# A graph kernel's first sage pass: own products from encoder-folded weights instead of encoded node blocks

## The chip, the cores and the metric

The program runs on one core of one Trainium2 chip. The metric is the device time in microseconds of one execution. Three executions of the kernel before took 4183.44, 4172.39 and 4171.36 us; the median is 4172.39 us.

## The reference

Four graph layers work one after the other on 6250 nodes of 128 features, over 100,000 edges sorted by their target. Only the last, a stack of four sage layers between an encoder and a decoder, is touched:

```python
def _sage(z, src, dst, Wl, bl, Wr, n_nodes):
    msg = z[src]
    agg = segment_sum(msg, dst)
    mean = agg / maximum(cnt, 1.0)
    return mean @ Wl.T + bl + z @ Wr.T
...
z = x @ enc_W.T + enc_b
z = relu(_bn(_sage(z, src, dst, Wl0, bl0, Wr0, n), g0, b0))
z = relu(_bn(_sage(z, src, dst, Wl1, bl1, Wr1, n), g1, b1))
z = relu(_bn(_sage(z, src, dst, Wl2, bl2, Wr2, n), g2, b2))
z = _sage(z, src, dst, Wl3, bl3, Wr3, n)
z = z @ dec_W.T + dec_b
```

x has 128 columns, z has 128 behind the encoder, 256 behind each of the first three layers and 128 behind the fourth. In the first layer z is the encoded x, so its own term is (x enc_W^T + enc_b) Wr0^T. Everything is in fp32; the tables of messages are kept as three bf16 parts whose sum is the fp32 value.

## The kernel before

Nodes lie along the free axis in regions of 6400 columns (x, ra, rb, rc, rd, re), features on the 128 partitions. 49 blocks of 128 nodes make up all nodes. There are six engines in the rows: PE (matmul), PEld (its weight loads), DVE, ACT, POOL (GpSimd) and SP, whose queue issues most DMAs.

Ahead of the first sage layer, norm_product_phase normalises x, multiplies it by the encoder and stores the encoded rows, split into three bf16 parts, as the table table_sage in memory. Its SP queue issues the 13 loads of the sage weights first; PE waits for all of them ahead of the first product, in multiply(0). Then x is stored to memory (x_kept), since later passes use its region, and sage_pass is called for the first time. It is called four times in all (k = 0 to 3), and each call gathers all messages and adds each block's own term:

- SP streams 147 dense steps (3 stretches of columns times 49 blocks): for each a slice of the counts matrix `dense` (L1739) and 128 rows of the table (L1740), into a ring of four slots. The issue for step n waits until PE has finished step n-4 (`stepped`). The second step's issue also waits until the first has landed.
- GpSimd gathers table rows of the remaining, "cold" edges by indirect DMA (L1753), four tiles a group, into a ring of four groups.
- PE walks over the cold groups, 52 of them in the passes k = 0 and 3: two or three dense steps (L1812: three bf16 parts times three matmuls of 512, 512 and 128 columns), then the own term of one block (L1796), then, in the first pass only, the encode of the next block (L1785), then the group's edge sums (L1846, 12 matmuls of up to 82 columns).
- ACT makes the block that the own term reads (z_block, a piece of rb). In the first pass it takes the encode's result from PSUM, adds enc_b and writes it (L1767); in the others it applies batchnorm's scale and shift and relu to the source (L1771).
- DVE makes one-hot matrices (L1871), evicts the edge sums (L1883, L1890), evicts the own term with its bias (L1900, L1903) and, three times, the dense sums (L1918, L1927).

The own term of the pass k = 0 has one source (the encoded block) and two outputs (rd, re): two fp32 matmuls of 128x128 columns. That of k = 3 has two sources (rd, re) and one output (ra): two matmuls of the same size. k = 1 and 2 have two of each, and twice the table's width. Each fp32 matmul stands in the trace as two records.

In the first pass's entry PE also multiplies the last layer's weights by the decoder (decode_weights, L1820 and L1821), DVE copies the products back (keep_decoded, L1941 to L1943) and PE waits for that (`decoded`) ahead of its first dense step. Every pass is closed by a barrier of all engines, and sage_phase, which multiplies the gathered means of the first layer by Wl0, follows.

Of the kernel before, what the change touches and what calls it, by code (L numbers as in the profile page):

```python
# [21 lines left out]
ALU = mybir.AluOpType  # L22
ACT = mybir.ActivationFunctionType
# [5 lines left out]
P = 128  # L29
# [245 lines left out]
def cols(region, start, width):  # L275
    return region[:, bass.ds(start, width)]
# [1390 lines left out]

def sage_pass(nc, gathers, name, table, width, hot_tiles, supers, idx, rel, iota_half, bases, room, aggs, own, inv_count, stats=None, decode=None):

# [26 lines left out]
    with Scope(nc, name) as s:  # L1696
# [11 lines left out]
        else:  # L1708
# [4 lines left out]
                                    for a, b in ((0, 1), (1, 1 + len(own["sources"]))))  # L1713
            assert ring_words + cold_groups * G // 2 <= REGION - (1 + len(own["sources"])) * P
        sums = s.ps("sums", [P, 2, 512])
        own_ps = s.ps("own", [P, 512])
        encoded_ps = s.ps("encoded", [P, 512]) if own["enc"] is not None else None
        dense_ps = s.ps("dense", [P, A * bank_cols])
# [3 lines left out]
        stepped, dense_kept, dense_added = (s.sem(n) for n in ("stepped", "dense_kept", "dense_added"))  # L1722
        z_encoded, z_made, own_summed, own_added = (s.sem("z_encoded"), s.sem("z_made"), s.sem("own_summed"),
                                                    s.sem("own_added"))
        own_tick = s.sem("own_tick")
# [31 lines left out]
        @block.scalar  # L1757
        def _(act):
            def make_z(i):

                if i > 0:
                    act.wait_ge(own_summed, i)
                    act.sem_inc(own_tick, 1)
                for k, source in enumerate(own["sources"]):
                    if own["enc"] is not None:
                        act.wait_ge(z_encoded, i + 1)
                        ins = nc.scalar.activation(z_block[:, k, :], encoded_ps[:, 0:P], ACT.Identity,  # L1767
                                                   bias=own["enc"][1])
                    else:
                        scale, shift = own["params"][k]  # L1770
                        ins = nc.scalar.activation(z_block[:, k, :], cols(source, i * P, P), ACT.Relu,  # L1771
                                                   bias=shift, scale=scale)
                ins.then_inc(z_made, 1)

            for j in range(cold_groups):
                for i in own_in[j]:
                    make_z(i)

        @block.tensor
        def _(pe):  # L1780
            def encode(i):

                if i > 0:
                    pe.wait_ge(z_made, i)
                nc.tensor.matmul(encoded_ps[:, 0:P], own["enc"][0], cols(own["sources"][0], i * P, P),  # L1785
                                 start=True, stop=True).then_inc(z_encoded, 1)

            def own_term(i):

                if i > 0:  # L1790
                    pe.wait_ge(own_added, i)
                pe.wait_ge(z_made, i + 1)
                K = len(own["sources"])
                for m in range(len(own["outs"])):
                    for k in range(K):
                        ins = nc.tensor.matmul(own_ps[:, m * P:(m + 1) * P], own["wr"][k][:, m * P:(m + 1) * P],  # L1796
                                               z_block[:, k, :], start=(k == 0), stop=(k == K - 1))
                ins.then_inc(own_summed, 1)
# [18 lines left out]
            def decode_weights():  # L1817
                wl, wr, dec, bias = decode[0:4]
                for j, (weights, k) in enumerate(((wl, 0), (wl, 1), (wr, 0), (wr, 1))):
                    nc.tensor.matmul(own_ps[:, j * P:(j + 1) * P], weights[:, k, :], dec, start=True, stop=True)  # L1820
                nc.tensor.matmul(encoded_ps[:, 0:1], dec, bias, start=True, stop=True).then_inc(decode_summed, 1)  # L1821

            if decode is not None:
                decode_weights()
                pe.wait_ge(decoded, 1)
            if own["enc"] is not None:
                encode(0)
            for j in range(cold_groups):
                h, r = j % RING, j % 2
                for n in steps_in[j]:  # L1830
                    dense_step(n)
                for i in own_in[j]:
                    own_term(i)
                    if own["enc"] is not None and i + 1 < BLOCKS:
                        encode(i + 1)
# [12 lines left out]
                ins.then_inc(summed, 1)  # L1848

        @block.vector  # L1850
        def _(dve):
# [41 lines left out]
            def add_own(i):  # L1893

                dve.wait_ge(own_summed, i + 1)
                M = len(own["outs"])
                for m, out in enumerate(own["outs"]):
                    into, found = cols(out, i * P, P), own_ps[:, m * P:(m + 1) * P]
                    if fresh:
                        ins = nc.vector.tensor_scalar(into, found, own["bias"][:, m:m + 1], None, ALU.add)  # L1900
                    else:
                        after_last_add(m)
                        ins = nc.vector.scalar_tensor_tensor(into, found, own["bias"][:, m:m + 1], into, ALU.add, ALU.add)  # L1903
# [34 lines left out]
            def keep_decoded():  # L1938
# [3 lines left out]
                nc.vector.tensor_copy(wr[:].rearrange("p k m -> p (k m)"), own_ps[:, 2 * P:4 * P])  # L1942
                nc.vector.tensor_tensor(out_b, encoded_ps[:, 0:1], dec_b, ALU.add).then_inc(decoded, 1)  # L1943

            nc.vector.tensor_copy(rel_half, rel[:, hot_groups * G:TILES]).then_inc(halved, 1)
            if decode is not None:
                keep_decoded()
            dve.wait_ge(halved, 1)
            starts = []
# [931 lines left out]
def gnn_kernel(nc, inp, out):  # L2881
# [3 lines left out]
    with sbuf:  # L2885
# [215 lines left out]
        with ExitStack() as st:  # L3101
            def w(name, shape, dt=F32):
# [7 lines left out]
            wl = [first_w[0]] + [w(f"wl{k}", [P, 2, P if k == 3 else H]) for k in range(1, 4)]  # L3110
            wr = [first_w[1]] + [w(f"wr{k}", [P, 2, P if k == 3 else H]) for k in range(1, 4)]
            flat = "p k m -> p (k m)"
            loads = Loads(nc, "sage", [(vec[:], inp["a_vec"]), (enc[:], inp["a_enc"]), (dec[:], inp["a_dec"]),
                                       (enc_b[:], inp["a_enc_b"].broadcast_to([P, P])),
                                       (iota_half[:], inp["wide_iota"][:, 0:WIN])]
                       + [(wl[k][:].rearrange(flat), inp[f"a_wl{k}"]) for k in range(4)]
                       + [(wr[k][:].rearrange(flat), inp[f"a_wr{k}"]) for k in range(4)])
            decoded_b = w("decoded_b", [P, 1])

            t3 = dram("table_sage0", (NP, PARTS * P), BF16)  # L3120
# [8 lines left out]

            sources, params, encoder, tab = [X], None, (enc[:], vec[:, 0:1]), t3  # L3130
            for k, (aggs, outs) in enumerate([([A], [D, E]), ([A, B], [A, B]), ([D, E], [D, E]), ([A], [A])]):
# [8 lines left out]
                own = dict(sources=sources, params=params, enc=encoder, wr=[wr[k][:, j, :] for j in range(K)],  # L3140
                           outs=outs, bias=inp_cols(vec, k, 0) if k < 3 else decoded_b[:])
                if len(aggs) == 2:
                    hot_tiles, supers = HOT_TILES, [(dense[0], u * SUPER_COLS, SUPER_COLS, u * SUPER_COLS) for u in range(SUPERS)]
                else:
# [12 lines left out]
                if k < 3:  # L3157
# [3 lines left out]
                    params = [(scale[:, m:m + 1], shift[:, m:m + 1]) for m in range(2)]  # L3161
                    sources, encoder = outs, None
            restore.await_all()
# [9 lines left out]
def host_layout(inputs):  # L3173
# [22 lines left out]
    o = {}  # L3196
# [63 lines left out]
    p = "L3_gnn_"  # L3260
    o["a_enc"], o["a_dec"] = g[p + "enc_W"].T, g[p + "dec_W"].T
    for k in range(4):
# [33 lines left out]
```

## Time and profile before

| | us |
|---|---|
| median of three runs | 4172.39 |
| profiled execution, its span | 4172.0 |
| entry of the first sage pass (2523.0 to 2534.8) | 11.8 |
| first to last own product, first sage pass | 266.86 |
| first to last own product, fourth sage pass | 259.11 |
| PE busy over the span | 3215.5 (77%) |
| GpSimd busy | 2748.1 (66%) |
| DVE busy | 2329.2 (56%) |
| ACT busy | 1233.7 (30%) |

The span is the time from the first to the last instruction of the one execution that was profiled. Busy times of matmuls overlap one another, since a matmul starts while the one ahead of it drains: what a matmul costs its engine is read from the distance between starts. A wait is put down to what released it last. The granted clock is that of TensorE as a share of 2.4 GHz (0.50 is 1.2 GHz).

### The profile page before, as it was taken

How to read it: one execution, taken by the hardware profiler on the slowest of the kernel's cores; microseconds unless marked ns; L12 is line 12 of the kernel's file. 1: busy time of each engine (PE TensorE's matmuls, PEld its weight loads, DVE VectorE, ACT ScalarE, POOL GpSimd, SP SyncE). 2: the span in 40 equal slices, each digit the busy share in tenths (PEclk: the TensorE clock that was granted, in tenths of full speed). 3: DMA queues.
4: the chain of work that ended last, by engine and by line, in shares of the span. 5: the costliest groups of instructions: out<-in, count | busy, mean ns of one | idle time of the engine just before them, and what ended most of it. 6: DMA issues, size and time to landing. Idle time of an engine off the chain costs nothing. (4 is left out here: it accounts for less than half of the span.)

```text
span 4172.0 us, 70128 instructions
## 1 busy us (share of the span) xinstructions
PE 3215.5 (77%) x23509; PEld 2308.5 (55%) x23621; DVE 2329.2 (56%) x7502; ACT 1233.7 (30%) x2805; POOL 2748.1 (66%) x2731
## 2 busy tenths in 40 slices
PE   2687777788777888764544457997999889997997
PEld 1576666676656566533332234564666666675554
DVE  5677777788755677666667772226233433234223
ACT  1333334344515455444322250002111031112112
POOL 1777777777725677547747756663777667775774
PEclk8799999999988999885555568998999989998998
DMA  5432444656764555313343548982999769996996
GB/s 179 115 78 68 98 96 94 129 107 123 127 163 110 130 135 136 96 37 80 81 94 82 102 92 270 281 271 86 298 306 301 254 225 304 306 302 205 296 292 187
DMA packets 522638, 702.42 MB, mean 168 GB/s; under 512 B 70731, under 2 KB 415858, under 8 KB 521382
## 3 DMA queue, kind: packets, MB, share of 16 engines
q1 hardware_dynamic: 414630, 435.93, 38.2%
q0 software_dynamic: 107648, 261.94, 22.5%
q8 instruction: 196, 3.21, 0.3%
q14 instruction: 164, 1.34, 0.1%
HBM read 579.08 MB, written 118.51 MB: 167 GB/s over the span
## 5 line engine op out<-in xcount | busy, mean ns | idle before, releaser
L1753 POOL DMA_INDIRECT pass_rows<-table_sage,src_idx x1040 | 995.5, 957 | 365.1 <-issue 296.4
L1164 POOL DMA_INDIRECT pass_rows<-table_tensor,src_idx x784 | 810.8, 1034 | 259.8 <-issue 231.8
L1812 PE MATMUL pass_dense_ps<-x 128*128 128x512 f16 x3528 | 602.7, 327 | 30.4 <-DMA x<-table_sage 28.5
L2737 POOL DMA_INDIRECT sort_rows<-table_sort,slot_idx x392 | 395.5, 1009 | 170.3 <-issue 117.6
L1812 PE MATMUL pass_dense_ps<-rb 128*128 128x512 f16 x2646 | 467.5, 332 | 30.8 <-DMA rb<-table_sage 26.8
L1812 PEld LDWEIGHTS pass_dense_ps<-x 128*128 128x128 bf16 x3528 | 335.2, 98 | 243.0 <-DMA x<-table_sage 30.4
L1399 POOL DMA_INDIRECT pass_rows<-table_gate,src_idx x314 | 327.4, 1043 | 170.0 <-issue 89.3
L1247 PE MATMUL pass_sums_ps<-pass_hot,pass_prod_a 128*128 128x128 f32 x1568 | 236.3, 298 | 185.5 <-DVE ra L1264 168.3
L1812 PEld LDWEIGHTS pass_dense_ps<-rb 128*128 128x128 bf16 x2646 | 229.2, 98 | 237.2 <-DMA rb<-table_sage 33.9
L1883 DVE TENSOR_TENSOR pass_scaled_sums<-pass_sums_ps,rc 128x52 f32<-128x52 f32 (+16 forms) x316 | 56.9, 221 | 516.6 <-PE pass_sums_ps L1846 479.5
L1247 PEld LDWEIGHTS pass_sums_ps<-pass_hot,pass_prod_a 128*128 128x128 f32 x1568 | 210.0, 207 | 230.2 <-DVE ra L1264 175.2
L1181 ACT ACTIVATE pass_hidden<-pass_hidden_ps 100x512 f32<-100x512 f32 x198 | 118.2, 597 | 603.8 <-PE pass_hidden_ps L1214 603.7
L1493 PE MATMUL pass_dense_ps<-pass_weighted,rd 128*128 128x512 f32 (+1 forms) x588 | 238.1, 553 | 70.7 <-DVE pass_weighted L1584 70.6
L1883 DVE TENSOR_TENSOR rb<-pass_sums_ps,rc 128x66 f32<-128x66 f32 (+10 forms) x104 | 24.1, 232 | 402.5 <-PE pass_sums_ps L1846 399.9
L2652 PE MATMUL sort_counts_ps<-sort_hot_key,sort_hot_low 128*128 128x512 bf16 (+4 forms) x323 | 137.1, 559 | 121.0 <-DVE sort_hot_key L2631 88.1
L1051 DVE TENSOR_TENSOR pass_y_ea<-pass_rows,rd 128x384 f32<-128x384 f32 x196 | 108.8, 555 | 216.4 <-DMA pass_rows<-table_tensor,src_idx 213.6
L1247 PE MATMUL pass_sums_ps<-pass_hot,rd 128*128 128x128 f32 x1568 | 225.9, 291 | 0.0
L1224 PE MATMUL pass_weight_ps<-fc,pass_hidden 100*128 100x128 f32 x1576 | 220.2, 285 | 0.0
L1846 PE MATMUL pass_sums_ps<-pass_hot,pass_rows 128*128 128x62 bf16 (+15 forms) x5040 | 199.1, 193 | 24.0 <-issue 14.0
L1493 PEld LDWEIGHTS pass_dense_ps<-pass_weighted,rd 128*128 128x128 f32 x588 | 119.0, 213 | 167.3 <-issue 87.5
L1846 PEld LDWEIGHTS pass_sums_ps<-pass_hot,pass_rows 128*128 128x128 bf16 x5040 | 189.8, 97 | 38.2 <-issue 29.7
L1224 PEld LDWEIGHTS pass_weight_ps<-fc,pass_hidden 100*128 100x128 f32 x1576 | 204.8, 201 | 10.7 <-issue 1.9
(388 smaller groups left out, 6422.4 us busy)
## 6 DMA issues: line engine op xcount, KB each, us to landing
rb<-dense SPq DMA_DIRECT2D x196, 288.0 KB, 3.6
x<-dense SPq DMA_DIRECT2D x294, 192.0 KB
x<-table_sage SPq DMA_DIRECT2D x294, 192.0 KB
dense<-re SPq DMA_DIRECT2D x10, 3136.0 KB, 23.8
rb<-dense SPq DMA_DIRECT2D x98, 309.5 KB, 3.7
pass_counts<-dense SPq DMA_DIRECT2D x147, 192.0 KB
rb<-table_sage SPq DMA_DIRECT2D x294, 96.0 KB, 4.2
dense<-x SPq DMA_DIRECT2D x6, 3136.0 KB, 26.4
```

Source lines behind the costliest of these rows:

```text
L1051: return self.nc.vector.tensor_tensor(out, a, b, ALU.mult)
L1164: nc.gpsimd.indirect_dma_start(rows[:, h, t, :], None, table, bass.IndirectOffsetOnAxis(ap=idx[:, at:at + 1], axis=0)).then_inc(gathered[h ...
L1181: nc.scalar.activation(hidden[:, q % 2, :], hidden_ps[0:HID, :], ACT.Silu, scale=1.0 / math.sqrt(BASIS)).then_inc(hidden_made, 1)
L1224: ins = nc.tensor.matmul(weight_ps[:, r, t * P:(t + 1) * P], hidden[:, r, t * P:(t + 1) * P], extra["w_fc2"], start=True, stop=True)
L1247: ins = nc.tensor.matmul(sums[:, r, a * WIN:(a + 1) * WIN], prod[:, r, t, :], hot[:, r, t, :], start=(t == 0), stop=(t == GROUP_TILES - 1))
L1399: nc.gpsimd.indirect_dma_start(rows[:, h, t, :], None, table, bass.IndirectOffsetOnAxis(ap=idx[:, at:at + 1], axis=0)).then_inc(gathered[h ...
L1493: ins = nc.tensor.matmul(dense_ps[:, at:to], messages[:, k, 0:P], weighted[:, n % 2, at:to], start=(b == 0), stop=(b == BLOCKS - 1))
L1753: nc.gpsimd.indirect_dma_start(rows[:, h, t, :], None, table, bass.IndirectOffsetOnAxis(ap=idx[:, at:at + 1], axis=0)).then_inc(gathered[h ...
L1812: ins = nc.tensor.matmul(dense_ps[:, a * bank_cols + at:a * bank_cols + to], table_ring[:, k, from_table:from_table + P], counts_ring[:, k ...
L1846: ins = nc.tensor.matmul(sums[:, r, a * P:a * P + reach], rows[:, h, t, at:at + P], hot[:, r, t, 0:reach], start=(t == 0 and part == 0), s ...
L2652: ins = self.nc.tensor.matmul(self.counts[:, at:at + wide], self.hot_low[:, (t // G) % 2, t % G, :], self.hot_key[r][:, at:at + wide], sta ...
L2737: nc.gpsimd.indirect_dma_start(rows[:, b, j, :], None, table, bass.IndirectOffsetOnAxis(ap=slot_idx[:, at:at + 1], axis=0)).then_inc(gathe ...
```

## The change

The encoder is multiplied into the own weights once, in the pass's entry: fold_encoder makes enc_W^T Wr0^T (one matmul with 256 columns, from a copy of the encoder with its rows on the partitions, `enc_rows`, loaded anew) and Wr0 enc_b (two matmuls with one column). keep_folded, on DVE, copies the product over Wr0 and adds the bias bl0. The own products then read x directly, with the folded weights; encode and make_z are gone from the first pass. PE waits for both hand-overs (`decoded`, `weights_folded`) ahead of its first dense step. The PSUM bank of the encodes is used by the fold.

```diff
-        encoded_ps = s.ps("encoded", [P, 512]) if own["enc"] is not None else None
+        width_of_outs = len(own["outs"]) * P
+        folded_ps = s.ps("folded", [P, 512]) if fold is not None else None
+        bias = own["bias"] if fold is None else fold[2]
...
-                    if own["enc"] is not None:
-                        act.wait_ge(z_encoded, i + 1)
-                        ins = nc.scalar.activation(z_block[:, k, :], encoded_ps[:, 0:P], ACT.Identity,
-                                                   bias=own["enc"][1])
-                    else:
-                        scale, shift = own["params"][k]
-                        ins = nc.scalar.activation(z_block[:, k, :], cols(source, i * P, P), ACT.Relu,
-                                                   bias=shift, scale=scale)
+                    scale, shift = own["params"][k]
+                    ins = nc.scalar.activation(z_block[:, k, :], cols(source, i * P, P), ACT.Relu,
+                                               bias=shift, scale=scale)
...
-            for j in range(cold_groups):
+            for j in range(cold_groups if fold is None else 0):
...
-            def encode(i):
-
-                if i > 0:
-                    pe.wait_ge(z_made, i)
-                nc.tensor.matmul(encoded_ps[:, 0:P], own["enc"][0], cols(own["sources"][0], i * P, P),
-                                 start=True, stop=True).then_inc(z_encoded, 1)
-
             def own_term(i):
                 if i > 0:
                     pe.wait_ge(own_added, i)
-                pe.wait_ge(z_made, i + 1)
+                if fold is None:
+                    pe.wait_ge(z_made, i + 1)
                 K = len(own["sources"])
                 for m in range(len(own["outs"])):
                     for k in range(K):
+                        z = z_block[:, k, :] if fold is None else cols(own["sources"][k], i * P, P)
                         ins = nc.tensor.matmul(own_ps[:, m * P:(m + 1) * P], own["wr"][k][:, m * P:(m + 1) * P],
-                                               z_block[:, k, :], start=(k == 0), stop=(k == K - 1))
+                                               z, start=(k == 0), stop=(k == K - 1))
...
-                nc.tensor.matmul(encoded_ps[:, 0:1], dec, bias, start=True, stop=True).then_inc(decode_summed, 1)
+                nc.tensor.matmul(folded_ps[:, 0:1], dec, bias, start=True, stop=True).then_inc(decode_summed, 1)
+
+            def fold_encoder():
+
+                enc_rows, enc_bias, _ = fold
+                wr = own["wr"][0]
+                for m in range(len(own["outs"])):
+                    nc.tensor.matmul(folded_ps[:, 1 + m:2 + m], wr[:, m * P:(m + 1) * P], enc_bias, start=True, stop=True)
+                nc.tensor.matmul(folded_ps[:, P:P + width_of_outs], enc_rows, wr, start=True, stop=True).then_inc(encoder_folded, 1)
             if decode is not None:
                 decode_weights()
+            if fold is not None:
+                fold_encoder()
+                pe.wait_ge(weights_folded, 1)
+            if decode is not None:
                 pe.wait_ge(decoded, 1)
-            if own["enc"] is not None:
-                encode(0)
             for j in range(cold_groups):
                 h, r = j % RING, j % 2
                 for n in steps_in[j]:
                     dense_step(n)
                 for i in own_in[j]:
...
-                        ins = nc.vector.tensor_scalar(into, found, own["bias"][:, m:m + 1], None, ALU.add)
+                        ins = nc.vector.tensor_scalar(into, found, bias[:, m:m + 1], None, ALU.add)
...
+                if fold is not None:
+                    dve.wait_ge(encoder_folded, 1)
+                nc.vector.tensor_tensor(out_b, folded_ps[:, 0:1], dec_b, ALU.add).then_inc(decoded, 1)
+
+            def keep_folded():
+                _, _, folded_bias = fold
+                dve.wait_ge(encoder_folded, 1)
+                nc.vector.tensor_copy(own["wr"][0], folded_ps[:, P:P + width_of_outs])
+                nc.vector.tensor_tensor(folded_bias, folded_ps[:, 1:1 + len(own["outs"])], own["bias"], ALU.add).then_inc(weights_folded, 1)
+                dve.wait_ge(weights_folded, 1)
...
+            decoded_b, folded_b, enc_rows = w("decoded_b", [P, 1]), w("folded_b", [P, 2]), w("enc_rows", [P, P])
             flat = "p k m -> p (k m)"
             loads = Loads(nc, "sage", [(vec[:], inp["a_vec"]), (enc[:], inp["a_enc"]), (dec[:], inp["a_dec"]),
-                                       (enc_b[:], inp["a_enc_b"].broadcast_to([P, P])),
+                                       (enc_b[:], inp["a_enc_b"].broadcast_to([P, P])), (enc_rows[:], inp["a_enc_rows"]),
...
-                          decode=(wl[3], wr[3], dec, vec[:, 2:3], vec[:, 1:2], decoded_b[:]) if k == 0 else None)
+                          decode=(wl[3], wr[3], dec, vec[:, 2:3], vec[:, 1:2], decoded_b[:]) if k == 0 else None,
+                          fold=(enc_rows[:], vec[:, 0:1], folded_b[:]) if k == 0 else None)
```

On PE, in the entry of the first sage pass (own_ps, encoded_ps, folded_ps are PSUM tiles; sage_early holds the first layer's weights, the encoder and the decoder; rb the ring of dense steps), before:

```order
L1820 MATMUL pass_own_ps<-sage_early,sage_wl 128x128 x2
L1820 MATMUL pass_own_ps<-sage_early,sage_wr 128x128 x2
L1821 MATMUL pass_encoded_ps<-sage_avec,sage_early 128x1
L1785 MATMUL pass_encoded_ps<-x,sage_early 128x128
L1812 MATMUL pass_dense_ps<-rb 128x512 x2
```

and after:

```order
L1812 MATMUL pass_own_ps<-sage_early,sage_wl 128x128 x2
L1812 MATMUL pass_own_ps<-sage_early,sage_wr 128x128 x2
L1813 MATMUL pass_folded_ps<-sage_avec,sage_early 128x1
L1820 MATMUL pass_folded_ps<-sage_avec,sage_early 128x1 x2
L1821 MATMUL pass_folded_ps<-sage_early,sage_enc_rows 128x256
L1804 MATMUL pass_dense_ps<-rb 128x512 x2
```

The first block's encode has made room for two one-column products and one of 256 columns; the first dense step follows in both.

On PE, in the body, around the first own term, before:

```order
L1812 MATMUL pass_dense_ps<-rb 128x128
L1796 MATMUL pass_own_ps<-rb,sage_early 128x128 x2
L1785 MATMUL pass_encoded_ps<-x,sage_early 128x128
L1846 MATMUL pass_sums_ps<-pass_hot,pass_rows 128x62 x12
L1812 MATMUL pass_dense_ps<-rb 128x512 x2
```

and after:

```order
L1804 MATMUL pass_dense_ps<-rb 128x512 x2
L1804 MATMUL pass_dense_ps<-rb 128x128
L1788 MATMUL pass_own_ps<-x,sage_early 128x128 x2
L1846 MATMUL pass_sums_ps<-pass_hot,pass_rows 128x62 x12
L1804 MATMUL pass_dense_ps<-rb 128x512 x2
```

The own product reads x instead of the block in rb, and the encode between it and the edge sums is gone; so it is in the other 47 groups that had one.

On DVE, in the entry (sage_decoded_b and sage_folded_b are bias columns), before:

```order
L1941 COPY sage_wl<-pass_own_ps 128x256
L1942 COPY sage_wr<-pass_own_ps 128x256
L1943 TENSOR_TENSOR sage_decoded_b<-pass_encoded_ps,sage_avec 128x1
L1871 TENSOR_TENSOR pass_hot<-sage_iota_half,rb 128x4x62 x2
L1855 TENSOR_LOAD bases
```

and after:

```order
L1942 COPY sage_wr<-pass_own_ps 128x256
L1945 TENSOR_TENSOR sage_decoded_b<-pass_folded_ps,sage_avec 128x1
L1950 COPY sage_early<-pass_folded_ps 128x256
L1951 TENSOR_TENSOR sage_folded_b<-pass_folded_ps,sage_avec 128x2
L1871 TENSOR_TENSOR pass_hot<-sage_iota_half,rb 128x4x62 x2
```

A copy of 256 columns and a small add stand ahead of the first one-hots.

## Rows read from the trace of the kernel before

**Rows 1.** The page, busy tenths of PE and of the DMA engines in 40 slices.
```profile
PE   2687777788777888764544457997999889997997
...
DMA  5432444656764555313343548982999769996996
```

**Rows 2.** Stretches: busy us (count) of PE, PEld, DVE, ACT, POOL; clock, DMA, GB/s.
```profile
2523.00:2534.80 11.80, 3.06 (x12) 2.71 (x12) 1.74 (x6) 0.37 (x1) 8.68 (x9) 0.50 1.00 369
...
2547.06:2813.92 266.86, 263.81 (x2118) 162.36 (x2116) 70.48 (x244) 17.62 (x48) 177.65 (x188) 1.00 0.91 280
3865.42:4124.53 259.11, 253.99 (x2022) 151.32 (x2020) 62.44 (x196) 42.12 (x96) 187.01 (x195) 1.00 0.93 292
...
2823.50:2834.00 10.50, 9.11 (x16) 4.11 (x16) 5.19 (x10) 0.00 (x0) 0.00 (x0) 0.67 0.01 2
```

**Rows 3.** Waits, first sage pass, first to last own product: total us, times, longest.
```profile
POOL pass_rows L1753 <- PE pass_sums_ps L1846: 36.6, 39, 2.3
...
PEld pass_dense_ps L1812 <- DMA rb<-table_sage: 2.6, 4, 1.1
...
PE pass_dense_ps L1812 <- DMA rb<-table_sage: 1.2, 2, 0.7
```

**Rows 4.** Timeline of PE, first sage pass, last two groups: start us, us, instruction.
```profile
2808.05 0.62 PE L1796 MATMUL pass_own_ps<-rb,sage_early 128*128 128x128 f32 x4
2808.51 0.39 PE L1785 MATMUL pass_encoded_ps<-x,sage_early 128*128 128x128 f32 x2
2808.74 0.61 PE L1846 MATMUL pass_sums_ps<-pass_hot,pass_rows 128*128 128x82 bf16 x12
...
2813.92 0.63 PE L1796 MATMUL pass_own_ps<-rb,sage_early 128*128 128x128 f32 x4
2814.38 0.61 PE L1846 MATMUL pass_sums_ps<-pass_hot,pass_rows 128*128 128x82 bf16 x12
```

**Rows 5.** The same in the fourth sage pass (the sister), same two groups.
```profile
4118.72 0.62 PE L1796 MATMUL pass_own_ps<-rb,sage_wr 128*128 128x128 f32 x4
...
4124.52 0.63 PE L1796 MATMUL pass_own_ps<-rb,sage_wr 128*128 128x128 f32 x4
```

**Rows 6.** Waits, fourth sage pass, first to last own product.
```profile
POOL pass_rows L1753 <- PE pass_sums_ps L1846: 10.8, 15, 1.4
PEld pass_dense_ps L1812 <- DMA rb<-table_sage: 6.6, 12, 1.1
...
PE pass_dense_ps L1812 <- DMA rb<-table_sage: 3.0, 7, 0.7
```

**Rows 7.** Timeline of PE, fourth sage pass, a group without and one with a wait.
```profile
3908.05 0.66 PE L1796 MATMUL pass_own_ps<-rb,sage_wr 128*128 128x128 f32 x4
...
3913.36 0.66 PE L1796 MATMUL pass_own_ps<-rb,sage_wr 128*128 128x128 f32 x4
...
3918.06 1.65 PE L1812 MATMUL pass_dense_ps<-rb 128*128 128x512 f16 x9 [0.72 <-DMA rb<-table_sage]
3919.54 0.66 PE L1796 MATMUL pass_own_ps<-rb,sage_wr 128*128 128x128 f32 x4
```

**Rows 8.** Timeline, entry of the first sage pass.
```profile
2522.28 0.33 SPq L305 DMA_DIRECT2D x_kept<-x  x1
...
2524.90 0.43 PE L1821 MATMUL pass_encoded_ps<-sage_avec,sage_early 128*128 128x1 f32 x2
...
2525.36 0.42 DVE L1941 COPY sage_wl<-pass_own_ps 128x256 f32<-128x256 f32 x1 [2.04 <-PE pass_encoded_ps L1821]
...
2526.24 0.80 PE L1785 MATMUL pass_encoded_ps<-x,sage_early 128*128 128x128 f32 x2 [0.91 <-DVE sage_decoded_b L1943]
...
2534.89 1.57 PE L1812 MATMUL pass_dense_ps<-rb 128*128 128x512 f16 x4 [7.85 <-DMA rb<-table_sage]
```

**Rows 9.** Table phase ahead: GB/s in 40 slices of 2430 to 2523 us, and timeline rows.
```profile
GB/s 56 28 0 0 0 0 0 32 246 159 158 153 157 167 130 109 103 96 317 320 32 0 0 0 0 0 27 269 0 180 143 272 74 225 20 276 106 190 191 105
...
2478.65 3.10 PE L653 MATMUL tab_product_ps<-sage_early,x 128*128 128x128 f32 x14 [1.72 <-DMA sage_wr<-in_a_wr]
```

More of the change, by code:

```diff
@@ L1665, in width_of, with sage_pass @@
     return next(width for width, end in zip(WIDTHS, HOT_CUTS[1:]) if tile < end)
-def sage_pass(nc, gathers, name, table, width, hot_tiles, supers, idx, rel, iota_half, bases, room, aggs, own, inv_count, stats=None, decode=None):
+def sage_pass(nc, gathers, name, table, width, hot_tiles, supers, idx, rel, iota_half, bases, room, aggs, own, inv_count, stats=None, decode=None, fold=None):
     A, G = width // P, GROUP_TILES
@@ L1722, in sage_pass @@
         stepped, dense_kept, dense_added = (s.sem(n) for n in ("stepped", "dense_kept", "dense_added"))
-        z_encoded, z_made, own_summed, own_added = (s.sem("z_encoded"), s.sem("z_made"), s.sem("own_summed"),
-                                                    s.sem("own_added"))
+        z_made, own_summed, own_added = s.sem("z_made"), s.sem("own_summed"), s.sem("own_added")
+        encoder_folded, weights_folded = s.sem("encoder_folded"), s.sem("weights_folded")
         own_tick = s.sem("own_tick")
@@ L1833, in _ @@
                     own_term(i)
-                    if own["enc"] is not None and i + 1 < BLOCKS:
-                        encode(i + 1)
                 if j >= 2:
@@ L1899, in add_own @@
                     if fresh:
-                        ins = nc.vector.tensor_scalar(into, found, own["bias"][:, m:m + 1], None, ALU.add)
+                        ins = nc.vector.tensor_scalar(into, found, bias[:, m:m + 1], None, ALU.add)
                     else:
                         after_last_add(m)
-                        ins = nc.vector.scalar_tensor_tensor(into, found, own["bias"][:, m:m + 1], into, ALU.add, ALU.add)
+                        ins = nc.vector.scalar_tensor_tensor(into, found, bias[:, m:m + 1], into, ALU.add, ALU.add)
                 ins.then_inc(own_added, 1)
@@ L1942, in keep_decoded @@
                 nc.vector.tensor_copy(wr[:].rearrange("p k m -> p (k m)"), own_ps[:, 2 * P:4 * P])
-                nc.vector.tensor_tensor(out_b, encoded_ps[:, 0:1], dec_b, ALU.add).then_inc(decoded, 1)
+                if fold is not None:
[7 more added lines that the diff above has]
+                dve.wait_ge(weights_folded, 1)
             nc.vector.tensor_copy(rel_half, rel[:, hot_groups * G:TILES]).then_inc(halved, 1)
@@ L1947, in _ @@
                 keep_decoded()
+            if fold is not None:
+                keep_folded()
             dve.wait_ge(halved, 1)
@@ L3117, in gnn_kernel @@
                        + [(wr[k][:].rearrange(flat), inp[f"a_wr{k}"]) for k in range(4)])
-            decoded_b = w("decoded_b", [P, 1])
             t3 = dram("table_sage0", (NP, PARTS * P), BF16)
@@ L3127, in gnn_kernel @@
             keep.start()
-            sources, params, encoder, tab = [X], None, (enc[:], vec[:, 0:1]), t3
+            sources, params, tab = [X], None, t3
             for k, (aggs, outs) in enumerate([([A], [D, E]), ([A, B], [A, B]), ([D, E], [D, E]), ([A], [A])]):
@@ L3139, in gnn_kernel @@
                                       room, clear=[r[:] for r in aggs])
-                own = dict(sources=sources, params=params, enc=encoder, wr=[wr[k][:, j, :] for j in range(K)],
+                own = dict(sources=sources, params=params, wr=[wr[k][:, j, :] for j in range(K)],
                            outs=outs, bias=inp_cols(vec, k, 0) if k < 3 else decoded_b[:])
@@ L3161, in gnn_kernel @@
                     params = [(scale[:, m:m + 1], shift[:, m:m + 1]) for m in range(2)]
-                    sources, encoder = outs, None
+                    sources = outs
             restore.await_all()
@@ L3260, in host_layout @@
     p = "L3_gnn_"
-    o["a_enc"], o["a_dec"] = g[p + "enc_W"].T, g[p + "dec_W"].T
+    o["a_enc"], o["a_dec"], o["a_enc_rows"] = g[p + "enc_W"].T, g[p + "dec_W"].T, g[p + "enc_W"]
     for k in range(4):
```

## The prediction

> **What bounds the kernel now.** I read the slices of the span first. The changed pass lies in the 25th to 27th of 40; PE is at nine tenths or more in the two that it fills, and in most of those of its three later sisters, and the DMA engines are at eight or nine tenths beside it [rows 1]. So two resources are close to full there, and the average over the span says nothing on which of them is late. The table of stretches parts the pass: an entry from 2523.0 to 2534.8 us, at half clock, in which PE is busy for 3.06 of 11.80 us; then, between the first and the last own product, 266.86 us, PE is busy for 263.81 us at the full clock, with a DMA share of 0.91 and 280 GB/s [rows 2]. The waits of that stretch name what little is left: PE stood 1.2 us for table transfers, while GpSimd, which issues the gathers, waited 36.6 us for PE [rows 3]. PE is the bound of the body, the transfers are a close second, and what leaves PE's queue there leaves the span. ACT and its encoded blocks are on no path: nothing in the body waits for ACT.
>
> **What goes: 48 encodes in the body.** Each encode is one fp32 128x128 matmul, recorded as two; the 0.39 us shown for the pair overlaps its neighbours and overstates the cost [rows 4]. The price is a distance between starts: the encode starts at 2808.51 and the edge sums behind it at 2808.74, so it holds PE's queue for 0.23 us; the own product before it takes 0.46 us to the encode's start, and in the last group, which has no encode, 0.46 us as far as the sums (2813.92 to 2814.38) [rows 4]. I take 0.224 us, the mean of groups with narrow and wide sums. One of the 49 encodes runs in the entry; 48 x 0.224 = 10.75 us. This is at the full clock, which the body has throughout [rows 2].
>
> **What takes its place in the body: the transfers.** Nothing is added to the body: the own product has the same two matmuls, which read x where they read rb. But the encode was also time in which a transfer could land. SP issues the counts and table of dense step n when step n-4 is done, so their lead is three steps and what stands between. The trace has a sister that shows the outcome: the fourth sage pass has the same dense steps, gathers and edge groups, and an own product of two matmuls too (two sources into one output rather than one into two), without an encode. Its own product and group of 27 dense records are 4118.72 to 4124.52, 5.80 us with a weight load's small wait in it [rows 5], where the same group here took 5.87 us [rows 4]. I laid all 48 distances between own products of the two passes side by side: 32 are shorter by 0.20 to 0.24 us in the sister; the other 16 differ by -0.66 to +1.13 us, where a wait fell in one or the other. The totals are 266.86 and 259.11 us [rows 2]: 7.75 us, not 10.75. The missing 3.0 us are in the sister's waits: PE stood 3.0 us for table transfers in 7 places instead of 1.2 us in 2 [rows 3, 6], PE's weight loads 6.6 instead of 2.6 us. One such group is in the rows: own product at 3913.36, a wait of 0.72 us, the next own product at 3919.54, 6.18 us, where the group before it, without one, took 5.31 [rows 7]. GpSimd waited only 10.8 us for PE there [rows 6], still not a bound. At 7.75 us less this pass would move 280 x 266.86 / 259.11 = 288 GB/s; the sister moves 292 [rows 2]. I take the sister's outcome, **-7.75 us**, and keep -10.75 (no new wait) and 0 (all of it turned into waits) as ends.
>
> The Trainium skill (DMA: Bandwidth & Descriptors, under "Where 436 GB/s comes from") puts the limit of transfers between HBM and SBUF at about 358 GB/s for a core. By that, 288 to 292 GB/s leave room, no wait would be new and the sum would be -10.75. The trace says otherwise: the sister has its seven waits at 292 [rows 2, 6]; not the mean rate but the landing time against a lead of three steps decides. So I leave that case as a rival.
>
> **What is added in the entry: the fold.** PE gets two one-column products and a 128x256 product behind the decoder's; DVE gets a 128x256 copy and a 128x2 add; PE waits for both. One of 49 encodes goes. At the entry's half clock an encode took 0.80 us and the decoder's one-column product 0.43 us [rows 8], so the fold costs at most 2 x 0.80 + 2 x 0.43 = 2.5 us on PE, then two DVE operations at 0.42 us or less (the 128x256 copy of the decoder's weights [rows 8]) with a hand-over of about as much again: about 4 us from 2525.3, PE free at some 2529 to 2530. What hides it: PE stood 7.85 us for the first table transfer and began the first dense step at 2534.89; that transfer queues behind the 3 MB store of x issued at 2522.28 [rows 8], and the change doesn't touch either. Cover left: 5 us. Uncovered, the fold would cost 2.5 to 4 us less the 0.80 of the encode. DVE's first one-hots come 2 us later, and the first edge sums, which need them, are behind three dense steps. Price: **0**.
>
> **What is added before the pass: one load.** The encoder's rows are a 14th part beside the 13 weight loads, 64 KB, issued by SP as the fifth. The first product of the table phase waits for the last load: 1.72 us for a-wr, until 2478.65. 64 KB more take 0.2 us at the 317 to 320 GB/s at which the engines drained there [rows 9], and SP needs about 0.33 us to issue a transfer, by that of the store of x [rows 8]. The loads have been waiting behind an older store, so the issue may be hidden. Ends 0 and +0.5, taken **+0.3 us**, since DVE behind that product runs the rest of the phase with little slack.
>
> **Sum.** -7.75 + 0 + 0.3 = -7.45 us. The profiled execution's span is 4172.0 us and the median of the three runs 4172.39, which is 0.4 more; I count on the median: 4172.4 - 7.45 = **4165.0 us**, 0.18% less. A measurement of this kernel can tell about 0.3% (12.5 us) from no change, so a forecast that comes true reads as no change.
>
> **Rivals.**
> - *No new waits.* The sister's extra waits are its own. For it: this pass already had waits where the sister had none (the +0.83 and +1.13 pairs). Against it: 7 places against 2. -10.75 + 0.3: 4161.9 us.
> - *The transfers keep the pace.* PE's gain becomes waiting: the waits come twice as often as in the sister, 6.0 us, or take it all. For it: share 0.91, nine tenths in the slices [rows 1, 2]. Against it: the sister keeps 292 GB/s in 259 us. -10.75 + 6.0 + 0.3 = -4.45: 4168.0 us; at worst 4172.7.
> - *The lead is too short, and it is slower.* If a group catches a wait like that of [rows 7], it loses 6.18 - 5.31 = 0.87 us, four times what its encode gave. At n such groups the pass is at -10.75 + 0.87 n; it decides from n = 13 of 48. At every second group, +10.1 + 0.3: 4182.8 us. Against it: the sister, with the same lead, has seven short waits, mostly under 0.7 us.
> - *The clock behind the pass.* All that follows begins some 8 us earlier, and the stretches at half clock may fall elsewhere. The phase behind the pass ran at a mean clock of 0.67 with PE busy for 9.11 of 10.50 us [rows 2], so some 7 us were at half clock, which cost up to 3.5 us. That lost stretch may go, or another come: -7.45 - 3.5 gives 4161.4 us, +3.5 gives 4168.5. Nothing in the change steers it.
>
> **How the numbers follow.** The forecast 0.60 (4163 to 4167), no new waits 0.12, a clock that helps 0.08, the transfers keep the pace or a clock that hurts 0.16, slower by the lead 0.04. The range goes from 4158 (no new waits and a kind clock together) to 4172 (all given back): 0.86 or so of the cases, of which I take some off for the scatter of the runs. Faster by over 0.3% (under 4159.9) needs the full 10.75 and a kind clock: 0.09. Slower by over 0.3% (over 4184.9) is the far end of the third rival: 0.03. Within 0.3%: 0.88.
>
> **What would show it.** In the changed profile the distance between own products should be 5.27 us where it was 5.49 early in the pass and 5.63 where it was 5.87 late; first to last own product 257 to 262 us; PE's waits for table transfers in the body 2 to 5 us instead of 1.2; the first dense step still starts about 12 us after the pass's first instruction, with PE's idle time before it shorter by the fold and not gone; the wait at the first product of the table phase 1.7 to 2.2 us; ACT idle in the whole pass. I am wrong if those distances stay at 5.49 (PE was not the bound), if the first dense step starts later than 12.5 us into the pass (the fold is exposed), or if a later phase moves by more than 2 us with the pass as forecast (the clock).

## The result and the profile after

The changed kernel took 4171.86 us in the median of 20 runs (4163.35 to 4181.01); the kernel before, run beside it, 4179.18 us in 20 runs (4171.32 to 4190.11). The ratio is 0.9979 with a 95% interval of 0.9970 to 0.9988: faster by 0.21%, some 7 to 9 us, and below the 0.3% that I had set as the least that can be told from no change. The profiled execution of the changed kernel has a span of 4167.3 us against 4172.0.

The page's slices look as before, and this is what a saving of 0.2% looks like there:

```profile
PE   2587787788777888764544547997899989997997
...
DMA  5432444656773555414344458992999769996996
```

The stretches tell more. The first is the entry, from the first instruction on PE to the first dense step; the second runs from the first to the last own product of the first pass, the third the same in the fourth (busy us of PE, PEld, DVE, ACT and POOL with their counts, then granted clock, DMA share, GB/s):

```profile
2531.51:2544.48 12.97, 4.18 (x17) 3.49 (x18) 2.33 (x8) 0.00 (x0) 9.50 (x10) 0.50 0.94 346
2555.92:2812.68 256.76, 253.65 (x2021) 151.59 (x2020) 70.46 (x244) 0.00 (x0) 178.88 (x187) 1.00 0.93 291
3862.72:4119.62 256.90, 253.35 (x2021) 151.47 (x2020) 62.49 (x196) 42.12 (x96) 185.78 (x195) 1.00 0.94 294
2822.50:2833.00 10.50, 8.94 (x16) 3.96 (x16) 5.64 (x10) 0.00 (x0) 0.00 (x0) 0.70 0.00 2
```

The body of the first pass has gone from 266.86 us [rows 2] to 256.76, by 10.10 us; ACT is idle in it, and the transfers run at 291 GB/s where they ran at 280. The last groups on PE's timeline, to be laid beside [rows 4]:

```profile
2807.04 0.62 PE L1788 MATMUL pass_own_ps<-x,sage_early 128*128 128x128 f32 x4
2807.50 0.61 PE L1846 MATMUL pass_sums_ps<-pass_hot,pass_rows 128*128 128x82 bf16 x12
...
2812.68 0.63 PE L1788 MATMUL pass_own_ps<-x,sage_early 128*128 128x128 f32 x4
2813.15 0.61 PE L1846 MATMUL pass_sums_ps<-pass_hot,pass_rows 128*128 128x82 bf16 x12
```

From own product to own product it is 5.64 us where it was 5.87, and the edge sums follow the own product by 0.46 us. Early in the pass it is 5.27 us where it was 5.49. Of the 48 distances, 36 are shorter by 0.22 to 0.23 us. The waits of the body (total us, times, longest), beside [rows 3]:

```profile
POOL pass_rows L1755 <- PE pass_sums_ps L1846: 25.4, 35, 2.1
...
PEld pass_dense_ps L1804 <- DMA rb<-table_sage: 3.6, 12, 1.2
...
PE pass_dense_ps L1804 <- DMA rb<-table_sage: 0.8, 1, 0.8
```

PE stood 0.8 us for a table transfer, once, against 1.2 us in two places before; its weight loads stood 3.6 us in 12 places against 2.6 in 4. Both together are 4.4 us against 3.8, in one execution of each; the fourth pass before had 9.6 [rows 6]. Whether the change added waits at all can't be told from one pair, and the further profiles below speak against it. The entry on PE's timeline, beside [rows 8]:

```profile
2531.51 1.19 PE L1812 MATMUL pass_own_ps<-sage_early,sage_wl 128*128 128x128 f32 x4 [11.02 <-PEq L238]
...
2533.35 0.43 PE L1813 MATMUL pass_folded_ps<-sage_avec,sage_early 128*128 128x1 f32 x2
2533.64 0.99 PE L1820 MATMUL pass_folded_ps<-sage_avec,sage_early 128*128 128x1 f32 x4
2534.49 1.20 PE L1821 MATMUL pass_folded_ps<-sage_early,sage_enc_rows 128*128 128x256 f32 x2
2544.48 1.97 PE L1804 MATMUL pass_dense_ps<-rb 128*128 128x512 f16 x5 [8.79 <-DMA rb<-table_sage]
```

The fold's three products stand there from 2533.64 to some 2535.7, and PE then still waits 8.79 us for the first table transfer. The first dense step starts 12.97 us into the pass; the prediction had named "later than 12.5 us" as a sign that the fold is exposed, and this is taken up below. The table phase ahead, beside [rows 9]:

```profile
2486.98 2.88 PE L653 MATMUL tab_product_ps<-sage_early,x 128*128 128x128 f32 x14 [2.17 <-DMA sage_wr<-in_a_wr]
```

The wait for the last load is 2.17 us where it was 1.72.

Summed over the two profiled executions: the phases ahead of the table phase came 7.64 us later in the changed kernel (PE's last products in the sort phase begin at 2453.81 against 2446.17), though nothing in them is changed; the table phase took 0.81 us more, the entry up to the first own product 0.41 us more, the body 10.10 us less, and all behind it 3.5 us less, of which 2.2 are the fourth pass's body. One profiled pair thus gives -4.7 us, and only the parts, not the spans, can be compared. The first instruction of this entry lies at 2515.9 to 2534.2 us in the ten profiles of this study, with the code ahead of it the same but for one load and, in three of them, the store of x.

### The profile page after: what moved, and what is told of

Its sections match the earlier page's. It is cut to its first block and busy times, and to the rows that moved or that the text cites. A ratio compares the mean times of both kernels' runs of the same rounds, so it can differ in the third digit from the quotient of the medians.

```text
span 4167.3 us, 69804 instructions
## 1 busy us (share of the span) xinstructions
PE 3207.5 (77%) x23417; PEld 2295.2 (55%) x23529; DVE 2332.6 (56%) x7504; ACT 1215.4 (29%) x2756; POOL 2753.4 (66%) x2731
```

## Experiments

The ratios stand against the kernel before in runs on the same chip, whose median was 4180.63 us beside the first four experiments and 4171.61 us beside the others; so kernels are compared by their ratios, and not by medians of different chips. The body is the time from the first to the last own product of the first sage pass. The quoted expectations call the changed kernel with the store of x moved e3, and the changed kernel with five slots e7.

**The additions alone.** The kernel before with the load and the fold, whose result goes to unused columns:

```diff
+                                       (enc_rows[:], inp["a_enc_rows"]),
...
             if decode is not None:
                 decode_weights()
+                fold_encoder()
+                pe.wait_ge(weights_folded, 1)
                 pe.wait_ge(decoded, 1)
...
+                nc.vector.tensor_copy(fold[3], encoded_ps[:, P:P + 2 * P])
+                nc.vector.tensor_tensor(fold[2], encoded_ps[:, 1:3], own["bias"], ALU.add).then_inc(weights_folded, 1)
```

> The kernel before with the additions of the change alone: the load of the encoder's rows, the fold's three products and the two DVE operations (the folded weights go to unused columns and are not read; the encodes stay). My theory: the load costs 0.2 to 0.8 us ahead of the pass, the fold nothing, since PE waits for the first table transfer anyway; the body from first to last own product stays at 266 to 268 us; median 0 to +1 us against before. Rival (the fold is exposed): first dense step later than 12.5 us into the pass, median +2 to +3 us.

Measured: ratio 0.9992 (0.9979 to 1.0005), no change. PE's timeline of the entry:

```profile
2534.15 1.20 PE L1821 MATMUL pass_own_ps<-sage_early,sage_wl 128*128 128x128 f32 x4 [12.03 <-PEq L238]
...
2536.27 0.99 PE L1827 MATMUL pass_encoded_ps<-sage_avec,sage_early 128*128 128x1 f32 x4
2537.13 1.20 PE L1828 MATMUL pass_encoded_ps<-sage_early,sage_enc_rows 128*128 128x256 f32 x2
2538.98 0.80 PE L1786 MATMUL pass_encoded_ps<-x,sage_early 128*128 128x128 f32 x2 [0.65 <-DVE sage_folded_b L1957]
2546.16 4.75 PE L1813 MATMUL pass_dense_ps<-rb 128*128 128x512 f16 x18 [6.39 <-DMA rb<-table_sage]
```

The first dense step comes 12.01 us after the first instruction; before it was 11.83. Fold and encode both fit, and 6.39 us of waiting are left. The body took 267.98 us. The fold costs nothing where it stands. By the interval's upper end the additions together cost at most 2.1 us.

**The removal alone.** No encode, own products of x with the weights as they are, neither fold nor load. The own term of the first layer leaves the encoder out.

```diff
-                fold_encoder()
-                pe.wait_ge(weights_folded, 1)
...
-                          fold=(enc_rows[:], vec[:, 0:1], folded_b[:]) if k == 0 else None)
+                          fold=(None, None, inp_cols(vec, 0, 0)) if k == 0 else None)
```

> The removal alone: no encodes, own products read x with the unfolded weights, no fold and no extra load (the own term of the first layer leaves the encoder out). My theory: body 256.5 to 259.5 us from first to last own product, median -7 to -10 us against before, and within 1 us of the changed kernel. Rival (transfers keep the pace): body above 262 us.

Measured: ratio 0.9967 (0.9955 to 0.9980), and this body:

```profile
2551.12:2806.72 255.60, 252.98 (x2022) 151.56 (x2020) 70.65 (x244) 0.00 (x0) 179.04 (x188) 1.00 0.93 293
```

255.60 us, which is 1.2 us below the changed kernel's and below what I had expected. The whole gain of the body is the removal. The ratio stands for -13.8 us (-8 to -19), where I had expected -7 to -10 and the body accounts for 11. The intervals of this run and of the changed kernel overlap, so a price of the additions isn't resolved by the times; that the additions alone gave no change speaks against one of several us, and the excess stays unexplained.

**The store of x moved behind the pass,** once in the changed kernel, once in the kernel before:

```diff
-            keep.start()
...
                 if k == 0:
+                    keep.start()
                     sage_phase(nc, "sage0", aggs, [wl[0][:, 0, :]], outs, chunk_halves)
```

> The changed kernel with the 3 MB store of x moved behind the first sage pass and its far edges, so that the first table transfer no longer queues behind it. My theory: PE's wait ahead of the first dense step shrinks from 8.8 us by 5 to 8 us to about 1 to 3, so the median falls by another 4 to 8 us against the changed kernel (-11 to -17 us against before); the fold is now almost or wholly bare, its cost being what separates this run from the next. Rival (the wait is the table's own, not the store's): nothing changes.

> The kernel before with the same move of the store. My theory: without the cover of the store the first dense step starts 1 to 2 us earlier after the pass's first instruction than in e3, which is the price of the fold laid bare (PE is then the late one); the rest as in e3, the body at 266 to 268 us. Rival (the fold costs nothing even so): both start their first dense step equally late.

Measured: with the fold 0.9956 (0.9941 to 0.9971), without it 0.9969 (0.9958 to 0.9980). Timelines of the two entries, of PE with two rows of its weight loads (PEld) and one of SP's queue (SPq), with the fold first:

```profile
2530.23 1.19 PE L1812 MATMUL pass_own_ps<-sage_early,sage_wl 128*128 128x128 f32 x4 [10.59 <-PEq L238]
...
2532.36 0.99 PE L1820 MATMUL pass_folded_ps<-sage_avec,sage_early 128*128 128x1 f32 x4
...
2535.07 6.27 PE L1804 MATMUL pass_dense_ps<-rb 128*128 128x512 f16 x27 [0.65 <-DVE sage_folded_b L1951]
...
2539.68 1.32 PEld L1804 LDWEIGHTS pass_dense_ps<-rb 128*128 128x128 bf16 x9 [0.18 <-DMA rb<-table_sage]
...
2545.99 0.66 PE L1788 MATMUL pass_own_ps<-x,sage_early 128*128 128x128 f32 x4
```

```profile
2520.85 1.19 PE L1820 MATMUL pass_own_ps<-sage_early,sage_wl 128*128 128x128 f32 x4 [10.14 <-PEq L238]
...
2522.69 0.42 PE L1821 MATMUL pass_encoded_ps<-sage_avec,sage_early 128*128 128x1 f32 x2
...
2524.03 0.80 PE L1785 MATMUL pass_encoded_ps<-x,sage_early 128*128 128x128 f32 x2 [0.91 <-DVE sage_decoded_b L1943]
...
2524.76 0.33 SPq L1739 DMA_DIRECT2D rb<-dense  x1
2524.78 0.13 PEld L1812 LDWEIGHTS pass_dense_ps<-rb 128*128 128x128 bf16 x2 [0.26 <-DMA rb<-table_sage]
2524.79 3.06 PE L1812 MATMUL pass_dense_ps<-rb 128*128 128x512 f16 x9
...
2528.47 1.65 PE L1812 MATMUL pass_dense_ps<-rb 128*128 128x512 f16 x9 [0.62 <-DMA rb<-table_sage]
...
2531.69 1.65 PE L1812 MATMUL pass_dense_ps<-rb 128*128 128x512 f16 x9 [1.57 <-DMA rb<-table_sage]
...
2537.94 0.66 PE L1796 MATMUL pass_own_ps<-rb,sage_early 128*128 128x128 f32 x4
```

The store was what the first table transfer queued behind: the first dense step comes 4.84 us after the first instruction with the fold and 3.94 without, where it was 11.8 to 13.0 in the seven profiles with the store in its place. With the fold PE now waits for DVE and not for DMA (0.65 us for the folded bias). The fold thus costs 0.90 us at the first dense step, just under the 1 to 2 expected. This is a lower bound of its bare price, since without the fold the transfer was just in time: SP issues the second step, which waits for the first to land, 3.91 us into the pass, and PE's weight loads stood 0.26 us for it.

At the first own product the fold cost nothing: it comes after 17.09 us without the fold, after 15.76 with it, and after 16.50 in the run below that has the same entry and five slots. Without the fold PE stood 0.62 and 1.57 us for the second and third step's transfers, which are issued only when the first has landed. SP issued these two steps about equally early in both runs (3.91 and 4.76 us into the pass without the fold, 3.80 and 4.65 with it), but PE got the third 10.84 us into the pass without the fold and 9.45 with it. So the fold's 0.90 us fell into a wait, and that the first own product came even earlier with the fold lies in how fast a transfer landed in one execution of each; why it did isn't shown. The clock was not the reason: the mean granted clock up to the first own product was 0.80 without the fold and 0.74 with it. Of the rivals named, none holds as it stood: the fold isn't free at the first step, but what it delays was due to wait anyway. The bodies took 255.90 us with the fold and 265.52 without.

By the ratios (0.9956 against 0.9979) the changed kernel gains 9.6 us by the move, more than the 4 to 8 expected; the intervals touch, and in the profiles the first own product comes 8.65 us earlier after the pass's first instruction (15.76 against 24.41).

**Each encode twice,** in the kernel before:

```diff
-                nc.tensor.matmul(encoded_ps[:, 0:P], own["enc"][0], cols(own["sources"][0], i * P, P),
-                                 start=True, stop=True).then_inc(z_encoded, 1)
+                for _ in range(2):
+                    ins = nc.tensor.matmul(encoded_ps[:, 0:P], own["enc"][0], cols(own["sources"][0], i * P, P),
+                                           start=True, stop=True)
+                ins.then_inc(z_encoded, 1)
```

> The kernel before with each encode done twice (the same product into the same place). My theory: PE bounds the body and an encode costs 0.22 us of its queue, so each own-to-own distance grows by 0.22 us and the body goes from 265.5 to 268 us to 276 to 279 us; median +9 to +11 us. Rival (the transfers keep the pace): the body grows by less than 6 us.

Measured: ratio 1.0024 (1.0006 to 1.0042), 10 us; body 276.23 us. Two groups on its timeline of PE, where two encodes hold the queue for 0.45 us (2585.23 to 2585.68) and own product follows own product after 5.72 us (5.49 in the kernel before):

```profile
2584.74 0.66 PE L1798 MATMUL pass_own_ps<-rb,sage_early 128*128 128x128 f32 x4
2585.23 0.61 PE L1786 MATMUL pass_encoded_ps<-x,sage_early 128*128 128x128 f32 x4
2585.68 0.53 PE L1848 MATMUL pass_sums_ps<-pass_hot,pass_rows 128*128 128x66 bf16 x12
...
2590.46 0.66 PE L1798 MATMUL pass_own_ps<-rb,sage_early 128*128 128x128 f32 x4
```

Bodies with none, one and two encodes a group are 255.6 to 256.8 us (three kernels), 265.5 to 268.0 (three) and 276.2 (one). Their means are 10.7 and 9.4 us apart. In 41 of the 48 distances the second encode costs 0.22 to 0.23 us, as the first one gave by its removal; the others hold waits. What stands in PE's queue is paid nearly one for one, in both directions: the rival that the transfers keep the pace is ruled out.

**Three slots and five in the ring of dense steps,** in the changed kernel, for all four passes:

```diff
-    stream = 4
+    stream = 3
```

and the same line with 5 for the other run.

> The changed kernel with three slots in the ring of dense steps in all four sage passes, so that a transfer is issued two steps ahead of its use and not three. It tests whether the lead is what hides the transfers. My theory (landing time against lead): the first pass's body, 255.6 to 256.8 us with four slots, grows by 20 us or more, with PE's waits for table transfers in most groups. Rival (the mean rate is what matters, and the engines have room): the body grows by less than 5 us.

> The changed kernel with five slots in the ring. My theory: PE's few waits for table transfers in the bodies go (0.8 us in the first pass's body, 3.0 in the last's before), the first body falls by 0.5 to 2 us and the last by 2 to 4, to about 255 us; median -2 to -8 us against the changed kernel. Rival (engines at their rate): no body moves by more than 1 us.

Measured: with three slots some 70 us more than the kernel before, 1.0167 (1.0135 to 1.0199); with five 0.9964 (0.9949 to 0.9978). The body of the first pass with three slots, its waits, and the body with five:

```profile
2556.95:2847.76 290.81, 263.56 (x2021) 150.05 (x2020) 70.35 (x244) 0.00 (x0) 177.15 (x186) 1.00 0.86 256
```

```profile
PEld pass_dense_ps L1804 <- DMA rb<-table_sage: 44.3, 67, 1.8
...
PE pass_dense_ps L1804 <- DMA rb<-table_sage: 24.9, 47, 1.5
```

```profile
2545.47:2799.70 254.23, 252.16 (x2022) 151.82 (x2020) 70.36 (x244) 0.00 (x0) 179.64 (x188) 1.00 0.92 293
```

One slot less costs 34 us in this pass, though the engines move only 256 GB/s in it: PE stands for transfers in 47 places. The fourth pass loses as much (292.54 us against 256.90). One slot more brings the first pass's body to 254.23 us, with no wait for a table transfer left, at 293 GB/s. It is the landing against the lead that decides, not the rate, as the prediction said; and with four slots the kernel sits just on the safe side. The fourth pass's body falls to 254.23 us with five slots, from 256.9 in the changed kernel:

```profile
3849.83:4104.06 254.23, 252.16 (x2022) 151.82 (x2020) 62.48 (x196) 42.13 (x96) 188.46 (x195) 1.00 0.93 296
```

So the two passes are equal once neither waits. The first body's gain, 2.5 us, is a little above the 0.5 to 2 that I had expected, the last's, 2.7, within its 2 to 4. The rates of these bodies, 256 to 296 GB/s, lie below the limit of some 358 GB/s that the Trainium skill gives (DMA: Bandwidth & Descriptors, "Where 436 GB/s comes from"); by it alone the run with three slots, at 256 GB/s, would have had no reason to wait, and it waited most. Nor does that figure bound this core: the entry before moved 369 GB/s [rows 2]. The two wide passes (k = 1 and 2) hardly move: 380.7 and 382.6 us with five slots, 380.8 and 382.7 with four, 384.1 and 385.2 with three.

**Both, the late store and five slots.**

> The changed kernel with both: the store of x behind the first sage pass, and five slots. My theory: the gains add, 8 us of the store and what e7 shows, median -16 to -22 us against before. Rival: the entry's gain and the ring's overlap, and it is no faster than e3.

Measured: 4149.96 us beside 4171.61 for the kernel before, ratio 0.9951 (0.9935 to 0.9966): the fastest of all, and its interval lies wholly below that of the change alone. Against the late store with four slots (0.9956) it isn't told apart by its time; the profile shows both gains, a first dense step after 4.84 us, and a body of 254.22 us (2532.41 to 2786.63):

```profile
2515.91 1.20 PE L1812 MATMUL pass_own_ps<-sage_early,sage_wl 128*128 128x128 f32 x4 [11.30 <-PEq L238]
...
2520.75 7.08 PE L1804 MATMUL pass_dense_ps<-rb 128*128 128x512 f16 x27 [0.65 <-DVE sage_folded_b L1951]
...
2532.41 0.66 PE L1788 MATMUL pass_own_ps<-x,sage_early 128*128 128x128 f32 x4
```

## Why the prediction was right, point by point

**What bounds the pass:** right. PE does; the run with two encodes and the one with none move the body by what they put into PE's queue.

**The encodes, -10.75 us:** right. The bodies with and without are 10.7 us apart on average (266.8 and 256.1 over three kernels each).

**What the transfers take back, +3.0 us, from the fourth pass:** this is the term that was wrong in size. The body's term was -10.1 us in the profiled pair and -10.7 in the means, and -7.75 in the sum. Of PE's waits for transfers I had forecast 2 to 5 us in the body, and 0.8 came; of the body itself 257 to 262 us, and it took 256.76. That a shorter queue would wait more is not borne out: the waits of PE and of its weight loads for transfers add up to 3.8, 6.0 and 0.9 us in the three profiles with one encode and to 4.4, 2.6 and 3.1 us in the three without. So the rival without new waits, which had 0.12, was nearer to the truth in the body than the forecast. The profile before did show a long fourth pass, but this is the smaller part of the error: in the seven profiles with four slots that pass, untouched, took 256.9 to 259.9 us, 258.3 on average, where I had read 259.11. The rest, 2.2 us on average, is not the luck of that profile: in every one the fourth pass waits more than the first pass without encodes (5.0 to 10.6 us by the same count). These waits are its own, and with five slots, where neither pass waits, both took 254.23 us. Why it waits more with four slots isn't shown. What spoke for the sister was a count of seven waits against two; what I should have asked is how much such a count varies in passes of the same shape, and the trace had one sample.

**The fold, 0:** right, and the cover was as named. The uncovered price was mis-sized: I had 2.5 to 4 us less 0.8, the bare fold costs 0.9 us or little more. The three products take 2.0 us of PE rather than 2.5, and PE formerly stood 0.91 us for the decoder's hand-over, which the fold now fills. I had charged the hand-over and not credited that wait. My sign for an exposed fold did come, 12.97 us against 12.5, and was a bad one: PE still waited 8.79 us for the transfer, so the fold was not what it waited for. I had set it from one profile; with the store in its place the first dense step comes after 11.83 to 12.38 us in the three profiles without a fold and after 12.02 to 12.97 in the four with one, each time behind a wait for the transfer.

**The load, +0.3:** the wait for the last load was 2.17 us against 1.72, but over the ten profiles it is 0.39 to 1.72 without the extra load and 0.25 to 2.17 with it. The distance from the phase's first transposes to that product averages 14.6 us without (four profiles) and 14.8 with (six). Inside the ends, and too small to be resolved.

**The clock behind the pass:** the phase behind ran at a mean clock of 0.70 with PE busy for 8.94 of 10.50 us, against 0.67 and 9.11 [rows 2]: a difference of 0.2 us, so this rival played no part here. My sign for it, a later phase that moves by more than 2 us, came too: the fourth pass's body is 2.2 us shorter. That body is at the full clock in both profiles, so the cause is not the clock; it lies within the 3 us by which this body scatters.

**The sum and the range.** -7.45 us forecast, -7.3 us between the medians; by the ratio's interval 5 to 12.5 us. The body's part was off by 2.4 to 3 us and the rest is scatter, so the closeness of the total owes something to luck. The predicted 4165.0 us was 6.9 us below the median of the 20 runs, for another reason: I took 4172.39, the middle of three runs, as the base, while 20 runs of the same kernel have 4179.18. The slowest of the three runs, 4183.44, was in plain sight, and I treated it as an outlier in a kernel whose runs range over 19 us. The result lies outside the 4163 to 4167 that had 0.60, and at the very end of the range, whose upper end stood for a gain wholly given back, which is not what happened. The base was the forecast's weakest term. Nor did a true forecast read as no change, as I had written: 20 runs of each kernel tell 0.2% apart.

## What to carry to other kernels

Price an instruction in a queue that is full by the distance between the starts of its neighbours with and without it, and look for a sister stage that already runs without it; but take the sister's waits from more than one execution, or as a range. When work moves into a cover, name what makes the cover: here it was a 3 MB store that nobody needed at that moment, and moving it brought about as much as the change itself. And before a bound is relieved, see how many slots the next one has: with four the transfers kept up, with three they would have eaten three times the gain.

## What the runs showed that I had not expected

One slot less in a ring of transfers cost 34 us of a 257 us stretch at 256 GB/s, while the same engines sustained 293 GB/s with one slot more: at that depth the time to land, not the bandwidth, sets the pace. The two wide passes, whose steps take longer, lost only 2 to 4 us by the same cut.

A first dense step that started 0.90 us later did not delay the first own product (15.76 us with the fold, 17.09 without): the steps behind it were waiting for transfers that the fold does not touch.

The phases ahead of this pass, untouched, scatter by 18 us over ten profiled executions, which is twice the effect under study; the bodies of the first and the fourth pass repeat to 1 to 3 us.
